# Decoder block on eight cores: both encoder biases directly behind the last cross sums, and the Gram of half 0 in two chunks

## The chip, the cores and the metric

The kernel runs on one Trainium2 chip, on all 8 cores. Each core computes one of the two sequences of the batch (four cores compute the same one). The time is the device time of the slowest core in microseconds (us).

## The reference

The input x has the shape 2 x 512 x 128, with a context of 2 x 77 x 128. Six residual steps follow one another, each on a normalised x:

```
x = x + windowed attention(norm(x))      (16 heads of 8, window of 32)
x = x + cross attention(norm(x), ctx)
x = x + feed-forward(norm(x))            (128 -> 512 -> 128, Gelu)
x = x + linear attention(norm(x))        (causal, gated)
x = x + cross attention(norm(x), ctx)    (with a padding mask)
x = x + expert layer(norm(x))
```

The change touches the expert layer. It reads, with y = norm(x), for one sequence of the batch:

```
base   = y @ W_base + b_base
h_n    = relu(y @ W_enc_n + b_enc_n)              n = 0..7, 32 wide each
recon  = h_n @ W_dec_n + b_dec_n
loss_n = mean((recon - y)^2)                      over all 512 tokens
best   = connected_idx[argmin_n loss_n]
out    = base + relu(y @ W_down_best + b_down_best) @ W_up_best + b_up_best
```

All 512 tokens enter one choice of the expert, so both halves of the sequence must be through the losses before the adapter can begin.

## The kernel before

A core handles its 512 tokens as two halves (b = 0, 1) of 256 tokens, each in two chunks (c = 0, 1) of 128. The halves are staggered: while one is on one engine, the other is on another. Each engine has its own instruction list, written out by hand as a list of calls; engines meet through semaphores (`wait_ge`, `then_inc`). An engine executes its list strictly in that order, so a wait holds back all that is listed behind it. There is no planner. Products accumulate in eight banks, `bank[b][0..3]`, each 128 x 512 in f32.

The loss is not computed from the reconstruction itself. For each chunk, `hx` holds the encoder outputs h (2 x 128), the normalised tokens (128) and a column of ones, and PE (the matrix engine) forms the Gram products of these, 128 x 257 for each group of four experts, accumulated over all four chunks of both halves. DVE (the vector engine) then weighs the Gram with products of the decoder weights (`weigh_gram`, line 963), and PE sums the rest (`losses`).

The steps around the change, with their lines:

- `cross_sums(1, 1, 2)` (line 1341) is the last work of the second cross attention for half 1. ACT (the scalar engine) forms the reciprocal of the sums (`invert_sums`, lines 514 and 516), DVE multiplies (`cross_outputs`, line 867), PE projects (`cross_output`, line 1164, into bank 1), and DVE adds to X (`add_cross`, line 736).
- After that a half has its statistics on DVE (lines 723, 726), Ln and Exp on ACT (`rsqrt_ln`, lines 417 and 420), the normalisation on DVE into `hx` (line 731), two transposes on PE (`transpose_xn`, line 1155, into bank 0) and the ACT copy into `xnT` (`copy_xnT`, line 427).
- `encoder_bias(b)` (line 1463) fills one bank with the bias by a product of one row of ones and the bias, 1 x 512. `encoders(b)` (line 1469) adds the products onto it. `encode(b)` on ACT (line 567) applies the Relu, one instruction for each chunk.
- `gram(b)` (line 1487) has eight PE instructions, four for each chunk. `base(b)` (line 1475) is the base product into bank 3; nothing needs it before the adapter's output is added to it.

On ACT the order is: Relu of half 0, square of half 0 (line 561), Ln and Exp of half 1, copy of half 1, Relu of half 1. On PE each f32 product shows as two instructions.

Of the kernel before, what the change touches and what calls it, by code (L numbers as in the profile page):

```python
# [24 lines left out]
ACT = mybir.ActivationFunctionType  # L25
# [3 lines left out]
P = 128  # L29
NROW = 2  # L30
NB = 2
S = 512
T = S // NB
NC = T // P
# [3 lines left out]
WIN = 32  # L38
# [8 lines left out]
NPAIR = NSTEP // 2  # L47
# [6 lines left out]
NE, EH, ER = 8, 32, 64  # L54
GR = 2 * P + 1
# [35 lines left out]
def decoder_kernel(nc, d, out):  # L91
    with ExitStack() as ctx:
        def sb(name, shape, dt=F32):
            return ctx.enter_context(nc.sbuf_tensor(name, shape, dt))

        def sbs(name, shape, dt=F32):
            return [sb(f"{name}{b}", shape, dt) for b in range(NB)]
# [4 lines left out]
        def sems(name):  # L102
            return [sem(f"{name}_{b}") for b in range(NB)]


        bank = [[ctx.enter_context(nc.psum_tensor(f"bank{b}{i}", [P, 512], F32)) for i in range(4)]
                for b in range(NB)]
# [6 lines left out]
        def w(key, name):  # L114
            tile, where = packs[key]
            lo, hi = where[name]
            return tile[:, lo:hi]
# [9 lines left out]
        ones = sb("ones", [P, P])  # L127
        ones_b = sb("ones_b", [1, P], BF16)
        zeros = sb("zeros", [P, 512], BF16)
        b_enc = sb("b_enc", [1, NE * EH])  # L130
# [13 lines left out]
        xnT = [xnT_row[:, T * b:T * b + WIN + T] for b in range(NB)]  # L144
# [56 lines left out]
        hx = sbs("hx", [P, NC, HX])  # L201
        xsq = sbs("xsq", [P, 1])
        sq_out = [by_sin[b][:, 0, :].rearrange("p (c e) -> p c e", c=NC) for b in range(NB)]
        gram_w = sb("gram_w", [P, 2, GR])
        gram_prod = win_exp[0][:, 1:3, 0:GR]
# [33 lines left out]
        stats_done, lnv_done, rstd_done, xn_done, xnT_ps, xnT_done, biased, out_ps, x_new = (sems(n) for n in  # L239
            ("stats_done", "lnv_done", "rstd_done", "xn_done", "xnT_ps", "xnT_done", "biased", "out_ps", "x_new"))  # L240
# [25 lines left out]
        enc_ps, enc_done, xsq_done, gram_done, down_ps, mid_done = (sems(n) for n in  # L266
            ("enc_ps", "enc_done", "xsq_done", "gram_done", "down_ps", "mid_done"))
        expert_ps, gram_w_done, loss_step, loss_ps, picked, up_part = (sem(n) for n in
            ("expert_ps", "gram_w_done", "loss_step", "loss_ps", "picked", "up_part"))
        GRAM_W = 9  # L270
        CHOSEN, DOWN_W, DOWN_B, UP_W = 5, 8, 9, 11

        block = ctx.enter_context(nc.Block())
# [7 lines left out]
        LN_ATT0, LN_X0, LN_F0, LN_ATT1, LN_GATE, LN_X1, LN_F1 = range(7)  # L281
        ADDED = {LN_ATT0: 0, LN_X0: 1, LN_F0: 2, LN_ATT1: 3, LN_X1: 4, LN_F1: 5}
# [5 lines left out]
        def tok(c):  # L288
            return slice(P * c, P * (c + 1))
# [4 lines left out]
        def halves(t):  # L294

            return t[:, 0:2 * T].rearrange("p (n t) -> p n t", n=2)
# [5 lines left out]
        def norm_target(b, ln, c):  # L302

            return hx[b][:, c, P:2 * P] if ln == LN_F1 else xn[b][:, c, :]
# [105 lines left out]
        def _(act):  # L410
# [153 lines left out]
            def encode(b):  # L564
                act.wait_ge(enc_ps[b], 1)
                for c in range(NC):
                    act.activation(hx[b][:, c, :].rearrange("p (n x) -> p n x", n=2)[:, :, 0:P],
                                   halves(bank[b][1])[:, c, :].rearrange("p (n h) -> p n h", n=2), ACT.Relu
                                   ).then_inc(enc_done[b], 1)

            def middle(b):
# [121 lines left out]
            invert_sums(1, 1)  # L693
            copy_xnT(0, LN_F1)
            encode(0)
            square_x(0)
            rsqrt_ln(1, LN_F1)
            copy_xnT(1, LN_F1)
            encode(1)
            square_x(1)  # L700
            middle(0)
# [5 lines left out]
        def _(dve):  # L707
# [235 lines left out]
            def loss_terms():  # L943

                dve.wait_ge(gram_w_done, GRAM_W)
                for b in HALVES:
# [11 lines left out]
            def weigh_gram():  # L958
                dve.wait_ge(gram_w_done, GRAM_W)
                dve.wait_ge(gram_done[0], 1)  # L960
                dve.wait_ge(gram_done[1], 1)
                for a in range(2):
                    dve.tensor_tensor_reduce(gram_prod[:, a, :], bank[0][(2, 0)[a]][:, 0:GR], gram_w[:, a, :], 1.0, 0.0,
                                             ALU.mult, ALU.add, loss_gram[:, a:a + 1]).then_inc(loss_step, 1)

            def route_table():
# [166 lines left out]
            normalise(1, LN_F1)  # L1133
            loss_terms()
            weigh_gram()
            choose()
            choose_down()
# [7 lines left out]
        def _(pe):  # L1145
# [6 lines left out]
            def transpose_xn(b, ln):  # L1152
                for c in range(NC):
                    pe.wait_ge(xn_done[b], NC * ln + c + 1)
                    mm = pe.transpose(bank[b][0][:, tok(c)], norm_target(b, ln, c), ident)  # L1155
                mm.then_inc(xnT_ps[b], 1)
# [177 lines left out]
            def cross_sums(b, l, r):  # L1334
                lo, hi = part(r)
                if r == 0:
                    pe.wait_ge(sT_done[b], len(FIRST) * (l + 1))
                    pe.wait_ge(sT_last[b], len(LAST) * (l + 1))
                for g in range(NG):
                    pe.wait_ge(xexp_done[b], NPAIR * l + 2 * r + g // 2 + 1)  # L1340
                    mm = pe.matmul(bank[b][0][WIN * g:WIN * (g + 1), 0:T], w("b", "same_head")[0:hi - lo, WIN * r:WIN * (r + 1)],  # L1341
                                   probs[b][0:hi - lo, NG * r + g, :], start=(r == 0), stop=(r == NR - 1))
                if r == NR - 1:
                    mm.then_inc(pv_ps[b], 1)

            def cross_output(b, l):
                pe.wait_ge(xo_done[b], l + 1)
                output(b, w("b", f"wo{l}"))
# [20 lines left out]
            def linear_projections(b):  # L1369
# [7 lines left out]
                if b:  # L1377
                    pe.wait_ge(gram_w_done, GRAM_W)
                else:
# [78 lines left out]
            def encoder_bias(b):  # L1458

                pe.wait_ge(small_in, SMALL)  # L1460
                pe.wait_ge(ones_set, 2)
                pe.wait_ge(x_new[b], ADDED[LN_F1])
                pe.matmul(bank[b][1][:, :], ones[0:1, :], b_enc[0:1, :].unsqueeze(1).broadcast_to([1, NC, NE * EH]),
                          start=True, stop=False, skip_group_check=True)

            def encoders(b):
                pe.wait_ge(xnT_done[b], X_LN[LN_F1])
                for c in range(NC):
                    mm = pe.matmul(halves(bank[b][1])[:, c, :], xnT[b][:, WIN + P * c:WIN + P * (c + 1)], w("e", "w_enc"),
                                   start=False, stop=True, skip_group_check=True)  # L1470
                mm.then_inc(enc_ps[b], 1)

            def base(b):
                for c in range(NC):
                    pe.matmul(bank[b][3][:, tok(c)], xnT[b][:, WIN + P * c:WIN + P * (c + 1)], w("e", "w_base"),
                              start=(c == 0), stop=False, skip_group_check=True)

            def gram(b):

                pe.wait_ge(x_one[b], 1)  # L1480
                if b:
                    pe.wait_ge(gram_done[0], 1)
                for c in range(NC):
                    pe.wait_ge(enc_done[b], c + 1)
                    begin, end = (b, c) == (0, 0), (b, c) == (NB - 1, NC - 1)
                    for a in range(2):
                        mm = pe.matmul(bank[0][(2, 0)[a]][:, 0:GR], hx[b][:, c, GR * a:GR * a + P],  # L1487
                                       hx[b][:, c, P * a:P * a + GR], start=begin, stop=end,
                                       skip_group_check=True)
                mm.then_inc(gram_done[b], 1)  # L1490

            def losses():

                loss = bank[1][0]
                pe.wait_ge(loss_step, 4)
                pe.matmul(loss[:, 0:NE], ones[:, :], loss_bias[:, :], start=True, stop=False, skip_group_check=True)
                for a in range(2):
                    pe.wait_ge(loss_step, 5 + a)
                    mm = pe.matmul(loss[:, 4 * a:4 * a + 4], loss_gram[:, a:a + 1].broadcast_to([P, P]), w("e", "of_expert"),
                                   start=False, stop=True, skip_group_check=True)  # L1500
                mm.then_inc(loss_ps, 1)
# [181 lines left out]
            cross_values(1, 1, 2)  # L1683
            cross_sums(1, 1, 2)
            encoder_bias(0)
            transpose_xn(0, LN_F1)
            cross_output(1, 1)
            encoders(0)
            encoder_bias(1)
            gram(0)  # L1690
            transpose_xn(1, LN_F1)
            base(0)
            encoders(1)
            gram(1)
            losses()
            keep_warm(bank[0][0], 10)
            base(1)
# [116 lines left out]
```

## Time and profile before

| what | value |
|---|---|
| time, median of 3 runs (lowest, highest) | 171.87 us (171.44, 175.17) |
| span of the profiled execution, slowest core (core 3) | 169.4 us |
| spans of the eight cores | 166.5 to 169.4 us |
| median less the profiled span | 2.47 us |
| PE / DVE / ACT / POOL busy | 146.0 / 94.8 / 81.1 / 19.7 us |
| granted PE clock, mean of the cores | 0.958 to 0.980 |

The span goes from the first to the last instruction of a core; the time holds what lies around it too. PE is listed twice in the profile: PE is the matmul side, PEld the loading of the stationary operand, which can overlap it. The ends of matmuls are modelled, so a piece in the timeline can reach a little into the next one; the chain of waits cuts them so that they add up.

### The profile page before, as it was taken

Reading aid. Unit: us, or ns where it says so; the run is one execution under the profiler, and the core shown is the slowest. Engines: PE = TensorE matmul, PEld = TensorE weight load, DVE = VectorE, ACT = ScalarE, POOL = GpSimd, SP = SyncE. Lnnn points to the kernel's source line nnn. Section 1 sums busy time; section 2 is a strip of 40 time slices with the busy share of each in tenths; the row PEclk is TensorE's granted clock in tenths of the full one; section 3 lists DMA queues with packets and bytes.
Section 4 is the critical chain, followed back from the end, with each engine's and each line's share of the span. In section 5 each row is a group of like instructions: output and inputs, shape, how many; then the busy total and the mean of one; then the engine's idle time right before and its main releaser. Section 6 shows DMA issues by size and latency. Waiting matters only on the chain.

```text
span 169.4 us, 3316 instructions; the slowest of 8 cores (166.5 to 169.4 us)
## 1 busy us (share of the span) xinstructions
PE 146.0 (86%) x1316; PEld 101.5 (60%) x1316; DVE 94.8 (56%) x274; ACT 81.1 (48%) x185; POOL 19.7 (12%) x51
## 2 busy tenths in 40 slices
PE   6369999979998799797888798898979999998852
PEld 2056897969877456454767575575754654456622
DVE  0064535396608927672425899916578971441692
ACT  3123704870476346576886775302252859553010
POOL 8300000000010050010010004710101000011030
PEclk9956999999999969999999999999999999999996
DMA  4898810000000000000000000000000000000002
GB/s 74 247 318 306 314 48 0 0 6 0 0 6 0 0 4 0 0 0 4 0 0 0 0 0 6 0 4 4 0 4 0 0 0 2 4 0 0 0 2 62
DMA packets 2737, 5.99 MB, mean 35 GB/s; under 512 B 464, under 2 KB 1633, under 8 KB 2594
## 3 DMA queue, kind: packets, MB, share of 16 engines
q1 hardware_dynamic: 2722, 5.78, 11.0%
q8 instruction: 10, 0.16, 0.4%
q14 instruction: 5, 0.04, 0.1%
HBM read 5.52 MB, written 0.26 MB: 34 GB/s over the span
## 4 chain that ended last, share of the span: by engine, by line
PE 56%; DVE 22%; ACT 12%; DMA 4%; issue 3%; SPq 1%; DVEq 0%
PE bank L1215 8%; PE bank L1160 7%; PE bank L1322 5%; DMA X<-in_x 4%; PE bank L1331 4%; PE bank L1341 4%; DVE shift L855 3%; PE bank L1431 3%; PE bank L1164 3%; PE bank L1487 2%; DVE stats L723 2%; PE bank L1300 2%; PE bank L1155 2%; ACT L412 2%; PE bank L1427 1%
## 5 line engine op out<-in xcount | busy, mean ns | idle before, releaser
L367 POOL TENSOR_TENSOR X<-X,rows 128x256 f32<-128x256 f32 x8 | 5.8, 725 | 115.2 <-DVE xn L731 93.0
L417 ACT ACTIVATE lnv<-mv,eps 128x2 f32<-128x2 f32 x14 | 4.1, 296 | 26.3 <-DVE mv L726 26.2
L1215 PEld LDWEIGHTS bank<-probs,q_win 128*128 128x128 f32 x128 | 15.3, 192 | 2.1 <-ACT probs L454 1.8
L1215 PE MATMUL bank<-probs,q_win 128*128 128x64 f32 x128 | 15.3, 273 | 1.3 <-DVE q_win L779 1.3
L855 DVE TENSOR_REDUCE shift<-bank 128x4 f32<-128x308 f32 x32 | 12.9, 468 | 1.5 <-PE bank L1300 1.5
L1322 PE MATMUL bank<-q_stack,k_stack 100*103 100x256 f32 (+1 forms) x48 | 11.9, 328 | 1.6 <-ACT q_stack L503 1.1
L1150 PE MATMUL bank<-zeros 128*128 128x512 bf16 x36 | 10.7, 449 | 1.3 <-POOL zeros L338 1.3
L846 DVE SCALAR_TENSOR_TENSOR q_stack<-bank,pack_b,q_stack 32x256 fp32r<-32x256 f32 x16 | 6.9, 472 | 8.8 <-ACT q_stack L496 8.7
L1322 PEld LDWEIGHTS bank<-q_stack,k_stack 100*103 100x103 f32 (+1 forms) x48 | 6.7, 167 | 7.9 <-ACT q_stack L503 2.8
L736 DVE TENSOR_TENSOR X<-X,bank 128x256 f32<-128x256 f32 x12 | 5.0, 421 | 11.0 <-PE bank L1164 9.1
L1155 PE MATMUL bank<-pack_a,xn 128*128 128x128 f32 x24 | 6.5, 332 | 5.0 <-DVE xn L731 4.9
L723 DVE BATCH_NORM_STATS2 stats<-X 128x6 f32<-128x128 f32 x24 | 5.8, 285 | 8.3 <-DMA X<-in_x 7.9
L786 DVE TENSOR_REDUCE shift_b<-bank 128x8 bf16<-128x512 f32 x8 | 5.5, 686 | 6.3 <-PE bank L1215 6.1
L1160 PE MATMUL bank<-xnT_row,pack_b 128*128 128x256 f32 x32 | 9.0, 423 | 0.0
L1341 PE MATMUL bank<-probs,pack_b 103*32 103x256 f32 (+1 forms) x96 | 8.9, 407 | 0.0
L1155 PEld LDWEIGHTS bank<-pack_a,xn 128*128 128x128 f32 x24 | 3.3, 147 | 9.3 <-issue 5.3
L509 ACT ACTIVATE probs<-bank,mask_col 103x512 f32<-103x512 f32 (+1 forms) x12 | 7.8, 686 | 1.9 <-PE bank L1322 1.9
L496 ACT ACTIVATE q_stack<-bank,pack_b 128x256 fp32r<-128x256 f32 x16 | 6.7, 483 | 4.0 <-PE bank L1160 3.9
L509 ACT ACTIVATE probs<-bank 103x512 f32<-103x512 f32 (+1 forms) x12 | 6.9, 596 | 3.0 <-PE bank L1322 2.8
L1331 PE MATMUL bank<-probs,vx 103*32 103x256 f32 (+1 forms) x96 | 8.3, 390 | 0.0
L459 ACT ACTIVATE win_exp<-bank 128x512 f32<-128x512 f32 x8 | 4.3, 600 | 7.7 <-PE bank L1221 7.7
L1411 PE MATMUL bank<-probs 128*64 128x256 f32 x64 | 8.0, 387 | 0.0
(204 smaller groups left out, 299.1 us busy)
## 6 DMA issues: line engine op xcount, KB each, us to landing
pack_b<-in_pack_b SPq DMA_DIRECT2D x1, 1272.5 KB, 11.8
pack_e<-in_pack_e SPq DMA_DIRECT2D x1, 782.0 KB, 13.5
pack_a<-in_pack_a SPq DMA_DIRECT2D x1, 709.5 KB, 9.1
pack_c<-in_pack_c SPq DMA_DIRECT2D x1, 514.0 KB, 9.9
pack_d<-in_pack_d SPq DMA_DIRECT2D x1, 481.0 KB, 11.6
pack_a<-in_pack_a SPq DMA_DIRECT2D x1, 400.0 KB, 6.1
pack_m<-in_pack_m SPq DMA_DIRECT2D x1, 328.0 KB, 9.8
w_up<-in_w_up SPq DMA_DIRECT2D x1, 260.0 KB
```

The source lines that it names most:

```text
L509: act.activation(probs[b][0:hi - lo, 2 * p:2 * p + 2, :], halves(bank[b][1 + p % 2])[0:hi - lo], ACT.Exp, bias=mask_col[0:hi - lo, p // 2: ...
L723: dve.bn_stats(stats[b][:, c, :], norm_source(b, ln)[:, c, :]).then_inc(stats_done[b], 1)
L846: dve.scalar_tensor_tensor(q_stack[b][low, g, :], bank[b][g][low, 0:T], w("b", f"bq{l}")[low, g:g + 1], q_stack[b][low, g, :].bitcast(F32) ...
L855: dve.tensor_reduce(shift[b][:, c, g, 0:GH], bank[b][g][:, 0:GK].rearrange("p (h k) -> p h k", k=S2), AX.X, ALU.max).then_inc(xa_max[b], 1)
L1150: pe.matmul(target[:, :], zeros[:, 0:P], zeros[:, :], start=True, stop=True)
L1155: mm = pe.transpose(bank[b][0][:, tok(c)], norm_target(b, ln, c), ident)
L1160: return pe.matmul(target, weights, xnT[b][:, NOW], start=True, stop=True)
L1215: mm = pe.matmul(bank[b][g][:, KEYS * n:KEYS * (n + 1)], q_win[b][:, n, :, :].rearrange("p i q -> p (i q)"), k_win[b][:, g, WIN * n:WIN * ...
L1322: mm = pe.matmul(halves(bank[b][1 + p % 2])[0:hi - lo, n, :], k_stack[l][0:STACK, g, :, :].rearrange("p h s -> p (h s)")[:, lo:hi], q_stac ...
L1331: pe.matmul(bank[b][3][WIN * g:WIN * (g + 1), 0:T], vx[l][0:hi - lo, r, g, :], probs[b][0:hi - lo, NG * r + g, :], start=(r == 0), stop=(r ...
L1341: mm = pe.matmul(bank[b][0][WIN * g:WIN * (g + 1), 0:T], w("b", "same_head")[0:hi - lo, WIN * r:WIN * (r + 1)], probs[b][0:hi - lo, NG * r ...
L1411: mm = pe.matmul(bank[b][g][64 * half:64 * half + 64, q_block(pair, REP * CH)], k_groups[b][:, g, q_block(n, CH)], q_heads[b][:, :, q_bloc ...
```

## The change

The encoder's bias and product move from bank 1 to bank 2 of their half (lines 568, 1463, 1469). The bias waits for the last Exp of the half's cross attention, whose scores were in bank 2, in place of the addition to X. Both biases stand directly behind the last cross sums. The Gram of half 0, and with it the whole Gram, accumulates in banks 1 and 0 of half 0 in place of banks 2 and 0, and waits for the addition to X that reads bank 1. `gram` now does one chunk for each call. The transposes of half 1 stand between the two chunks of half 0. The base product of half 0 moves from before the encoders of half 1 to behind them. No instruction of DVE, ACT, POOL or SP changes its place.

```
+        GRAM_BANK = (1, 0)
...
-                                   halves(bank[b][1])[:, c, :].rearrange("p (n h) -> p n h", n=2), ACT.Relu
+                                   halves(bank[b][2])[:, c, :].rearrange("p (n h) -> p n h", n=2), ACT.Relu
...
-                    dve.tensor_tensor_reduce(gram_prod[:, a, :], bank[0][(2, 0)[a]][:, 0:GR], gram_w[:, a, :], 1.0, 0.0,
+                    dve.tensor_tensor_reduce(gram_prod[:, a, :], bank[0][GRAM_BANK[a]][:, 0:GR], gram_w[:, a, :], 1.0, 0.0,
...
-                pe.wait_ge(x_new[b], ADDED[LN_F1])
-                pe.matmul(bank[b][1][:, :], ones[0:1, :], b_enc[0:1, :].unsqueeze(1).broadcast_to([1, NC, NE * EH]),
+                pe.wait_ge(xexp_done[b], 2 * NPAIR)
+                pe.matmul(bank[b][2][:, :], ones[0:1, :], b_enc[0:1, :].unsqueeze(1).broadcast_to([1, NC, NE * EH]),
...
-                    mm = pe.matmul(halves(bank[b][1])[:, c, :], xnT[b][:, WIN + P * c:WIN + P * (c + 1)], w("e", "w_enc"),
+                    mm = pe.matmul(halves(bank[b][2])[:, c, :], xnT[b][:, WIN + P * c:WIN + P * (c + 1)], w("e", "w_enc"),
...
-            def gram(b):
+            def gram(b, c):
                 pe.wait_ge(x_one[b], 1)
+                pe.wait_ge(x_new[0], ADDED[LN_F1])
                 if b:
                     pe.wait_ge(gram_done[0], 1)
-                for c in range(NC):
-                    pe.wait_ge(enc_done[b], c + 1)
-                    begin, end = (b, c) == (0, 0), (b, c) == (NB - 1, NC - 1)
-                    for a in range(2):
-                        mm = pe.matmul(bank[0][(2, 0)[a]][:, 0:GR], hx[b][:, c, GR * a:GR * a + P],
...
-                mm.then_inc(gram_done[b], 1)
+                pe.wait_ge(enc_done[b], c + 1)
+                begin, end = (b, c) == (0, 0), (b, c) == (NB - 1, NC - 1)
+                for a in range(2):
+                    mm = pe.matmul(bank[0][GRAM_BANK[a]][:, 0:GR], hx[b][:, c, GR * a:GR * a + P],
...
+                if c == NC - 1:
+                    mm.then_inc(gram_done[b], 1)
...
             encoder_bias(0)
+            encoder_bias(1)
             transpose_xn(0, LN_F1)
             cross_output(1, 1)
             encoders(0)
-            encoder_bias(1)
-            gram(0)
+            gram(0, 0)
             transpose_xn(1, LN_F1)
+            gram(0, 1)
+            encoders(1)
             base(0)
-            encoders(1)
-            gram(1)
+            gram(1, 0)
+            gram(1, 1)
             losses()
```

## Rows read from the trace of the kernel before

**Rows 1.** The page: span, busy time of each engine, granted clock in 40 slices.

```profile
span 169.4 us, 3316 instructions; the slowest of 8 cores (166.5 to 169.4 us)
...
PE 146.0 (86%) x1316; PEld 101.5 (60%) x1316; DVE 94.8 (56%) x274; ACT 81.1 (48%) x185; POOL 19.7 (12%) x51
...
PEclk9956999999999969999999999999999999999996
```

**Rows 2.** The chain of waits: start us, us, engine and what it writes, line, count.

```profile
145.42 0.66 PE bank L1164 x4
...
146.17 0.43 DVE X L736
...
149.19 0.71 PE bank L1164 x4
149.90 0.86 PE bank L1469 x4
150.77 1.05 PE bank L1463 x2
151.82 1.93 PE bank L1487 x8
153.75 0.23 PE bank L1155 x2
...
154.53 1.15 PE bank L1469 x4
...
155.70 0.40 ACT hx L567
...
156.23 1.99 PE bank L1487 x8
```

**Rows 3.** The timeline, 147 to 154 us: start, length, instruction, idle time before.

```profile
147.42 1.12 PE L1463 MATMUL bank<-b_enc,ones 1*128 1x512 f32 x2
...
147.99 0.60 DVE L731 TENSOR_SCALAR hx<-X,mv,rstd 128x128 f32<-128x128 f32 x2 [0.60 <-ACT rstd L420]
...
148.47 0.32 PEld L1155 LDWEIGHTS bank<-pack_a,hx 128*128 128x128 f32 x2 [0.76 <-DVE hx L731]
...
149.02 0.39 ACT L427 ACTIVATE xnT_row<-bank 128x256 f32<-128x256 f32 x1 [0.34 <-PE bank L1155]
...
149.19 0.71 PE L1164 MATMUL bank<-pack_b,oT 128*128 128x128 f32 x4 [0.21 <-DVE oT L867]
...
150.81 0.66 ACT L567 ACTIVATE hx<-bank 128x256 f32<-128x256 f32 x2 [1.31 <-PE bank L1469]
...
151.75 0.29 ACT L417 ACTIVATE lnv<-mv,eps 128x2 f32<-128x2 f32 x1
...
152.31 0.60 DVE L731 TENSOR_SCALAR hx<-X,mv,rstd 128x128 f32<-128x128 f32 x2 [1.07 <-ACT rstd L420]
...
153.81 0.61 PE L1475 MATMUL bank<-pack_e,xnT_row 128*128 128x128 f32 x4
154.01 0.38 ACT L427 ACTIVATE xnT_row<-bank 128x256 f32<-128x256 f32 x1 [1.73 <-PE bank L1155]
```

**Rows 4.** The timeline, an earlier normalisation of half 1 and its copy.

```profile
128.59 0.60 DVE L731 TENSOR_SCALAR xn<-X,mv,rstd 128x128 f32<-128x128 f32 x2 [0.60 <-ACT rstd L420]
...
129.62 0.39 ACT L430 ACTIVATE xnT_row<-bank 128x256 f32<-128x256 f32 x1 [1.06 <-PE bank L1155]
```

**Rows 5.** Busy time by stretch, core 3: stretch, length, PE, PEld, DVE, ACT, POOL, clock.

```profile
56.00:58.00 2.00, 1.33 (x8) 0.74 (x7) 1.84 (x6) 0.66 (x2) 0.00 (x0) 1.00 0.00 0
58.00:60.00 2.00, 1.45 (x4) 0.66 (x4) 1.87 (x8) 1.56 (x5) 0.00 (x0) 1.00 0.00 0
60.00:62.00 2.00, 2.00 (x11) 0.93 (x12) 0.20 (x1) 0.98 (x2) 1.72 (x3) 0.61 0.00 0
62.00:64.00 2.00, 2.00 (x6) 1.61 (x6) 0.48 (x1) 0.69 (x2) 0.78 (x1) 0.54 0.03 8
...
147.00:158.30 11.30, 10.41 (x54) 6.66 (x44) 3.99 (x17) 4.63 (x18) 1.45 (x2) 1.00 0.00 0
```

More of the change, by code:

```diff
@@ L1476, in base @@
                               start=(c == 0), stop=False, skip_group_check=True)
-            def gram(b):
+            def gram(b, c):
                 pe.wait_ge(x_one[b], 1)
+                pe.wait_ge(x_new[0], ADDED[LN_F1])
                 if b:
                     pe.wait_ge(gram_done[0], 1)
-                for c in range(NC):
-                    pe.wait_ge(enc_done[b], c + 1)
-                    begin, end = (b, c) == (0, 0), (b, c) == (NB - 1, NC - 1)
-                    for a in range(2):
-                        mm = pe.matmul(bank[0][(2, 0)[a]][:, 0:GR], hx[b][:, c, GR * a:GR * a + P],
-                                       hx[b][:, c, P * a:P * a + GR], start=begin, stop=end,
-                                       skip_group_check=True)
-                mm.then_inc(gram_done[b], 1)
+                pe.wait_ge(enc_done[b], c + 1)
+                begin, end = (b, c) == (0, 0), (b, c) == (NB - 1, NC - 1)
+                for a in range(2):
+                    mm = pe.matmul(bank[0][GRAM_BANK[a]][:, 0:GR], hx[b][:, c, GR * a:GR * a + P],
+                                   hx[b][:, c, P * a:P * a + GR], start=begin, stop=end,
+                                   skip_group_check=True)
+                if c == NC - 1:
+                    mm.then_inc(gram_done[b], 1)
             def losses():
```

## The prediction

> **What bounds the kernel now.** I read the page first. The span is 169.4 us, the matrix engine (PE) is busy for 86% of it, and its granted clock is full in all slices but a few [rows 1]. The runs shown have a median of 171.87 us, so this execution has 2.47 us outside its span; the sum below is made against 169.4 and then gets these 2.47 us. Then I followed the chain of waits through the stretch that the change touches, 147.4 to 158.2 us [rows 2]. The chain stays on PE there: the output product of half 1, the encoders of half 0, a bias product (1.05 us), the eight Gram instructions of half 0 (1.93 us), and the two transposes of half 1. Then it crosses to ACT for the copy, comes back for the encoders of half 1, makes one hop to ACT (Relu), and ends with the Gram of half 1. The timeline of the same stretch [rows 3] shows what PE waited for. It stood idle 0.21 us before the output product (for DVE's oT), about 0.1 us before the encoders of half 1, and 0.57 us before the Gram of half 1. So under 0.9 us of idle time is there to be won. The work itself is the same before and after: the edit removes no product and adds none.
>
> I write B for the bias product, T transposes, O output product, E encoders, G Gram, with the half behind it. Old order: B0, T0, O1, E0, B1, G0 (all), T1, base, E1, G1. New order: B0, B1, T0, O1, E0, G0 chunk 0, T1, G0 chunk 1, E1, base, G1.
>
> **The waits that the edit exchanges.** B now waits for the last Exp of its half in place of the addition to X. The last cross sums, directly ahead of B0 on the queue, need the same Exp of half 1, so nothing is added. B1 could not come early in bank 1, as O1 and the addition to X behind it use that bank up to about 150.4 us; in bank 2 it can. The wait for that addition of half 0 goes to the Gram, which now writes bank 1; it is over at 146.60 [rows 2], before B0 begins. Seven more wait instructions stand in PE's queue, since each Gram chunk repeats them. At least they cost nothing, being handled while the array works or while PE stalls anyway. At most they cost what an unexplained gap of the chain shows: from the Relu's end (156.10) to the Gram (156.23) it is 0.13 us for four waits [rows 2] (155.70 + 0.40 is 156.10), so 0.03 each and 0.2 in all. I take 0, because five of the seven stand behind matmuls in progress or in front of a semaphore that comes later. No DMA, SP or POOL instruction moves, except that POOL's addition for half 1 follows its normalisation; what POOL does next waits for the choice of the expert, behind the losses, so 0.6 us there is hidden.
>
> **Half 0 and O1, later.** B0 runs 147.42 to 148.54 and T0 starts at 148.47, right at its end [rows 3], with hx barely ready. B1 behind it takes its full 1.05 us [rows 2]: nothing hides it. So PE is free at 148.54 + 1.05 = 149.59. T0 behind running work takes 0.23 (as T1 behind G0 did [rows 2]), to 149.82. O1 no longer waits for oT; run without a wait, the same product of half 0 took 0.66 [rows 2], so it ends at 150.48 against 149.90. Of B1's 1.05 us, 0.47 is soaked up (0.21 of idle time, 0.28 in the transposes' slower pace), and 0.58 is left. E0 takes 0.86 behind O1 and ends at 151.34. The Relu starts at 151.39 against 150.81 [rows 3]; xnT of half 0 comes at 149.86 + 0.39 = 150.25, not late.
>
> **G0 chunk 0.** B1 used to cover the Relu. That cover is gone. From the end of E1 to the first Gram instruction it is 156.23 - 155.68 = 0.55 us [rows 2], so PE idles 0.55 and G0 chunk 0 runs from 151.89 for half of 1.93, that is 0.97, to 152.86.
>
> **T1.** On the other side, O1 late by 0.58 makes DVE's addition and statistics late by 0.58, and ACT's Relu and square too. ACT reaches the Ln of half 1 behind them at 151.75 + 0.58 = 152.33, and hx of half 1 starts 0.56 later (151.75 to 152.31 now [rows 3]), at 152.89. From the start of hx to the ACT copy of the transposes, where no other PE work is in the way, it is 1.03 us in two rows (128.59 to 129.62 [rows 4], 147.99 to 149.02 [rows 3]). So PE waits again, about 0.4 us, T1 is done at 153.88, and the copy starts at 153.92 against 154.01 now. The half Gram taken from in front of T1 thus gives 0.09 us and not its 0.97: hx is what is late next.
>
> **G0 chunk 1, E1, G1.** The copy is over at 154.30. PE does G0 chunk 1 meanwhile, 153.88 to 154.85, and so outlasts the copy by half a microsecond. E1 follows with 0.86 (as E0 behind O1), not the 1.15 that it took behind a wait, and ends at 155.71 against 155.68. Base (0.61 recorded [rows 3], and 154.42 - 153.98 = 0.44 beyond T1's end) lies in the 0.55 us of the Relu: free. At its full recorded 0.61 it would outlast it by 0.06. G1 starts at 156.26, 0.03 later than now. All behind it is the same code and moves with it.
>
> The sum, as shifts of PE's milestones against now: end of O1 +0.58 (B1 1.05, less 0.47), start of G0 +0.07 (B1's 1.05 out from behind E0, 0.55 of bared Relu in), end of T1 -0.10 (chunk 1's 0.97 out, the wait for hx and T1's pace at it in), start of E1 +0.32 (chunk 1 0.97 in, the copy's wait out), end of E1 +0.03 (its pace, -0.29), start of G1 +0.03. The seven waits can only add to it, so I take +0.1.
>
> **Bounds.** Lower: B1 cannot be hidden more than the soak plus T0's start at 148.47, so O1 is late by 0.5 at least, and the end moves by -0.05. Upper: B1 1.12, T0 0.51 (148.47 to 148.98, where the 0.21 of idle time before O1 begins) and O1 0.71 at full recorded length from 148.54 [rows 3] make O1 end at 150.88, late by 0.98; T1 then ends at 154.28, chunk 1 takes 1.0 and E1 1.15, which gives 156.43, +0.75, and the waits' 0.2 beside it: +0.95.
>
> **Rivals.**
> 1. Faster: B1 is largely hidden. PE's ends in the records are modelled, its weight side idles 0.76 us before T0 in the same timeline, and O1 waited 0.21. If T0 and O1 kept their times, hx of half 1 would keep its own, the copy would start at 152.31 + 1.03 = 153.34 and not 154.01, and chunk 1 and E1 would end at 153.30 + 0.97 + 0.86 = 155.13: -0.55, 171.3 us. Against it: behind E0 the same B1 held the Gram back for its full 1.05 although the Relu had been done. Chance 0.15.
> 2. Slower, by pace: the new order has three places where PE hands over to a semaphore (Relu, hx twice) and seven more waits. If each piece takes its recorded length and not its pace in a stream, it is the +0.95 above, 172.8 us. It decides where O1 ends past 150.7. For it: E1 took 1.15 behind a wait; against: E0, O1 and T1 in a stream all ran at the short pace. Chance 0.12.
> 3. Slower, by the clock: PE's new idle pieces (0.55 and 0.4 within 2 us, then 0.1 to 0.5 before G1) bring the granted clock down. In 56 to 60 us PE was busy for 1.33 and 1.45 of each 2 us, and then the clock fell to 0.61 and 0.54 of full in the next two stretches, its level of 1.2 GHz for most of it, though PE had work [rows 5]. That costs (0.39 + 0.46) x 2 = 1.7 us of PE time. Here it would fall on chunk 1, E1 and G1, all on the chain: 169.5 + 1.7 + 2.47 = 173.7 us. It decides if the clock is below full before 158.3. Against: 147 to 158.3 now holds 0.89 us of idle time at a clock of 1.00 [rows 5], and the new order adds little to the total. Chance 0.06.
> The Trainium skill's page TensorE: Matmul & The Clock Gate (section "A second HAM failure mode: psum-queue depth-cycling") says that short idle pieces between groups of matmuls can by themselves make the clock swing, which speaks against this change; by that rule the third rival's time would be the result, and the trace agrees at 60 us but not at 154 to 158 us, where similar gaps left the clock at 1.00.
>
> **Numbers.** The forecast case has 0.67: 169.4 + 0.1 + 2.47 = 172.0 us. The range takes in the first rival (171.3, and 0.2 more as the lowest of the three runs before is 0.43 under their median) and the second with a little spread: 171.1 to 173.0. A measurement of this kernel tells about 2% from no change, 3.4 us; no case reaches that, only a clock dip twice as long as the one seen would, so 0.01 faster, 0.97 within, 0.02 slower.
>
> **What would show it.** Right: PE's T0 about 1.0 us behind the end of B0; O1 without an idle piece before it, and ending some 0.6 us later after the last sums; a new idle piece of about 0.55 before the Gram and of 0.4 before T1; no idle piece before E1; and from B0's start to G1's end 10.8 to 10.9 us (now 147.42 to 158.22). Wrong: T0 starting less than 0.8 us behind B0's end (rival 1), E1 longer than 1.1 us or base outlasting the Relu (rival 2), a granted clock under 1 in this stretch (rival 3). The forecast would also fall if ACT had work in another order than listed, so that the Ln of half 1 came before the Relu; the code fixes that order.

## The result and the profile after

The changed kernel took 173.83 us in the median (173.24 to 174.74) against 171.91 us for the kernel before; the ratio is 1.0099, with a 95% interval of 1.0052 to 1.0145. That is above the range of 171.1 to 173.0 us. The interval leaves out 1 and stays under 2%: the kernel is slower, by 1.7 us by the ratio. The time is that of the third rival (173.7 us, chance 0.06), and the sign of that rival shows, a granted clock under 1 in this stretch.

The page of the changed kernel, in the order of [rows 1]: span, busy times, granted clock in 40 slices.

```profile
span 171.8 us, 3313 instructions; the slowest of 8 cores (167.7 to 171.8 us)
...
PE 147.6 (86%) x1309; PEld 104.1 (61%) x1316; DVE 94.9 (55%) x274; ACT 81.2 (47%) x185; POOL 19.8 (12%) x51
...
PEclk9999999999999759999999999999999999956998
```

The one thing that strikes here is the clock. But for a dip near 60 us it is full through the long middle, as before; slices 36 and 37 (150 to 159 us) show 5 and 6, where [rows 1] have 9. It is back after that. The busy times of DVE and ACT differ by 0.1 us at most.

The busy time by stretch of the same core (core 2): stretch, length, PE, PEld, DVE, ACT, POOL, then the clock, the third number from the end.

```profile
148.00:150.00 2.00, 2.00 (x10) 1.00 (x8) 1.03 (x3) 0.84 (x3) 0.72 (x1) 1.00 0.00 0
150.00:152.00 2.00, 1.88 (x7) 1.23 (x5) 1.16 (x5) 0.31 (x2) 0.00 (x0) 0.59 0.00 0
152.00:154.00 2.00, 1.43 (x5) 0.84 (x4) 0.02 (x1) 1.44 (x6) 0.00 (x0) 0.50 0.00 0
154.00:156.00 2.00, 2.00 (x7) 1.62 (x6) 0.58 (x2) 0.47 (x2) 0.72 (x1) 0.50 0.00 0
156.00:158.00 2.00, 2.00 (x8) 1.62 (x8) 0.00 (x0) 0.00 (x0) 0.00 (x0) 0.70 0.00 0
```

The clock falls to the lower of its two levels (0.50, 1.2 GHz) 2.9 us after B0's start at 147.44, as E0 starts, and stays there for about 7 us. Read the column of PE's busy time with it: from 146 to 150 us, ahead of the fall, PE was busy for 2.00 of each 2 us. The one idle piece ahead of the fall is 0.12 us long and stands directly before E0, which waits for the copy. The new idle piece ahead of the Gram (0.57 us, in the third row) comes only when the clock is already down.

The kernel's structure can be compared where the clock did not fall. The chain of waits on core 3 of the changed kernel, whose clock stayed full in this stretch: start, length, engine and line. All lines from 271 on stand one higher than before, later ones up to two.

```profile
145.69 1.91 PE bank L1464 x4
147.60 0.39 PE bank L1156 x2
...
148.53 1.15 PE bank L1470 x4
...
149.70 0.66 ACT hx L568 x2
...
151.21 0.36 DVE hx L732
...
151.61 0.58 PE bank L1156 x2
152.19 0.88 PE bank L1488 x4
153.07 0.86 PE bank L1470 x4
153.93 0.44 PE bank L1476 x4
154.38 0.12 issue
154.50 1.99 PE bank L1488 x8
...
156.66 0.43 DVE win_exp L964
```

And the chain of core 2, where it fell:

```profile
147.51 1.91 PE bank L1464 x4
149.42 0.39 PE bank L1156 x2
...
150.36 2.09 PE bank L1470 x4
...
152.47 0.40 ACT hx L568
...
153.00 2.05 PE bank L1488 x4
155.06 0.43 PE bank L1156 x2
155.48 1.71 PE bank L1488 x4
157.19 0.92 PE bank L1470 x4
158.12 0.44 PE bank L1476 x4
158.56 0.12 issue
158.68 1.99 PE bank L1488 x8
...
160.84 0.43 DVE win_exp L964
```

Everything up to T0 has the same lengths. Then E0 takes 2.09 us for 1.15 and chunk 1 of the Gram 1.71 for 0.88. E1, at the full clock again, takes 0.92 for 0.86. Between them chunk 0 takes 2.05 for some 1.1, which swallows the wait for hx and pushes the end of T1 by another half microsecond. These make 0.94 + 0.5 + 0.83 + 0.06, 2.3 us.

One number sums this stretch up, and serves for all runs below: the time from the start of B0 to the start of DVE's first weighing of the Gram (line 963 before, 964 here), read from the timeline of each core. On core 3 these are 145.62 and 156.66, on core 2 147.44 and 160.84.

| kernel | cores at the lower clock in the stretch | B0 to the weighing, clock full | where it fell |
|---|---|---|---|
| before | 0 of 8 | 10.97 us | |
| changed | 4 of 8 (cores 2, 4, 5, 6) | 11.04 us | 13.37 to 13.41 us |

So the new order by itself costs 0.07 us, and the fall of the clock costs 2.33 to 2.37 us on half of the cores. The time is that of the slowest core, so it can show a fall on any one of eight. It need not show the whole of it: in this execution the slowest core, with the fall, has a span of 171.8 us, and the slowest without one 170.3 (core 0). All cores of both kernels also differ in short dips of the clock elsewhere, which the spans hold too.

### The profile page after: what moved, and what is told of

It reads as the page before. It is cut to its first block, busy times and chain, and to the rows that moved or that the text cites. A ratio compares the mean times of both kernels' runs of the same rounds, so it can differ in the third digit from the quotient of the medians.

```text
span 171.8 us, 3313 instructions; the slowest of 8 cores (167.7 to 171.8 us)
## 1 busy us (share of the span) xinstructions
PE 147.6 (86%) x1309; PEld 104.1 (61%) x1316; DVE 94.9 (55%) x274; ACT 81.2 (47%) x185; POOL 19.8 (12%) x51
## 4 chain that ended last, share of the span: by engine, by line
PE 56%; DVE 23%; ACT 11%; DMA 4%; issue 4%; SPq 1%; DVEq 0%
PE bank L1216 9%; PE bank L1161 6%; PE bank L1323 5%; PE bank L1342 4%; PE bank L1332 4%; DMA X<-in_x 4%; PE bank L1488 3%; DVE shift L856 3%; PE bank L1432 3%; PE bank L1165 2%; PE bank L1156 2%; PE bank L1301 2%; DVE q_win L780 2%; PE bank L1470 2%; DVE stats L724 2%
## 5 line engine op out<-in xcount | busy, mean ns | idle before, releaser
L1323 PE MATMUL bank<-q_stack,k_stack 100*103 100x256 f32 (+1 forms) x48 | 12.6, 345 | 1.9 <-ACT q_stack L504 1.3
L1323 PEld LDWEIGHTS bank<-q_stack,k_stack 100*103 100x103 f32 (+1 forms) x48 | 7.3, 179 | 8.1 <-ACT q_stack L504 2.8
L1151 PE MATMUL bank<-zeros 128*128 128x512 bf16 x33 | 9.9, 455 | 1.5 <-POOL zeros L339 1.3
L1161 PE MATMUL bank<-xnT_row,pack_b 128*128 128x256 f32 x32 | 9.7, 450 | 0.0
```

The costliest lines, as they stand in the source:

```text
L1151: pe.matmul(target[:, :], zeros[:, 0:P], zeros[:, :], start=True, stop=True)
L1161: return pe.matmul(target, weights, xnT[b][:, NOW], start=True, stop=True)
L1323: mm = pe.matmul(halves(bank[b][1 + p % 2])[0:hi - lo, n, :], k_stack[l][0:STACK, g, :, :].rearrange("p h s -> p (h s)")[:, lo:hi], q_stac ...
```

## The experiments

Theory 1: the clock falls because B0 and B1 in a row are 2 us of products that use one row of the array only. Theory 2: the idle pieces and handovers of the new order bring it down. Theory 3: it is a matter of how the stretch lies in time, whatever PE does in it. Ratios are to the kernel before, measured on the same chip beside each run.

**Full rows.** The changed kernel with the bias products over 128 rows; the bias stands in row 0 and the other 127 rows are zero. POOL sets the zeros early in the kernel, and the load of the bias waits for that (both left out here; "...." marks what is left out of a line).

```
-   pe.matmul(bank[b][2][:, :], ones[0:1, :], b_enc[0:1, :]....broadcast_to([1, NC, NE * EH]), ...)
+   pe.matmul(bank[b][2][:, :], ones[:, :], b_enc[:, :]....broadcast_to([P, NC, NE * EH]), ...)
```

> The changed kernel, with the two bias products made over all 128 rows in place of one (weights of ones 128 x 128; the bias stands in row 0 and the other 127 rows are zero), so the result and the length of each product (about 0.5 us each of two pieces) stay the same. Theory 1 (the clock falls because some 2 us of PE's time before T0 keeps only one row of the array at work): no core shows a clock under 1.00 between B0 and the weighing of the Gram; B0's start to the weighing is 11.0 us on all 8 cores; ratio to before about 1.000 to 1.002, 172.0 us. Theory 2 (the new idle pieces and the handovers bring the clock down): the order is unchanged, so about 4 of 8 cores still fall to 0.50, 13.4 us on these, ratio about 1.01. Theory 3 (nothing but the phase of the clock's window against the kernel): as theory 2.

Measured: ratio 1.0005 (0.9978 to 1.0033). B0 to the weighing is 10.89 us on all 8 cores. The stretches of its slowest core (core 4; B0 starts at 148.57):

```profile
148.00:150.00 2.00, 2.00 (x16) 0.85 (x9) 1.25 (x7) 1.19 (x4) 0.18 (x1) 1.00 0.00 0
150.00:152.00 2.00, 1.88 (x11) 1.35 (x10) 0.92 (x4) 0.47 (x2) 0.55 (x1) 1.00 0.00 0
152.00:154.00 2.00, 1.43 (x7) 0.74 (x5) 0.51 (x4) 1.44 (x6) 0.00 (x0) 1.00 0.00 0
```

The clock is 1.00 in each. B0 starts 1.1 us later here than on core 2 of the changed kernel, so the two are compared by their distance from B0: in the 3.9 us that end 2.9 us behind B0's start, PE is busy for 3.80 us on both. The order is the same, the pair of products takes 1.98 us in both, and the idle pieces of 0.12, 0.57, 0.27 and 0.12 us are those of the changed kernel's cores at the full clock, each 0.15 us earlier. Only the rows differ. Theory 2 falls with this run, and the loss of the changed kernel is gone.

**The double in the old order.** The kernel before, with B0 done twice in a row.

```
             encoder_bias(0)
+            encoder_bias(0)
             transpose_xn(0, LN_F1)
```

> The kernel before, with the bias product of half 0 done twice in a row into the same bank (the second overwrites the first); all else in the old order, B1 behind E0. Theory 1: two one-row products in a row are there again, so about half of the cores fall to 0.50 for some 6 us behind them and B0's start to the weighing is about 13 us or more on these, and 11.0 plus 0.5 on the others; ratio about 1.01 to 1.015. Theory 2: the old order has only its own idle pieces (0.21, 0.1, 0.57 us), the clock stays at 1.00, and only the work of the double remains: +0.5 us, ratio 1.003. Theory 3: a few cores may fall, as in any kernel shifted by 1 us.

Measured: ratio 1.022 (1.0116 to 1.0324). Five of 8 cores fell; the others have 11.66 us. It is more than expected: on three of the fallen cores the stretch takes 14.95 us, on two 12.92. The chain of its slowest core (core 5) shows why:

```profile
147.39 1.91 PE bank L1463 x4
...
150.23 2.03 PE bank L1469 x4
152.26 2.00 PE bank L1463 x2
154.27 3.36 PE bank L1487 x8
```

The old order has B1 and the whole Gram on the chain behind E0. B1 and most of the Gram run at the lower clock here: 2.00 us for 1.05 and 3.36 for 1.93. On the two cores with 12.92 us the low clock lasted only 3.4 us. None of the parts of the change is in this kernel, only the pair.

**Its control.** The same place, but the extra product has 128 rows.

```
+            def full_rows():
...
+                pe.matmul(bank[0][1][:, :], ones[:, :], w("a", "cos"), start=True, stop=True)
...
+            full_rows()
             encoder_bias(0)
```

> The control of the run with the double: the kernel before, with one more product of the same length ahead of B0 in the same bank, but over 128 rows (weights of ones, moving operand 128 x 512 from a table). Theory 1: no fall of the clock, +0.5 us (11.5 from B0's extra product to the weighing), ratio 1.003. Theory 2: the same as theory 1 here. Theory 3 (an extra 1 us before T0 moves the stretch against the clock's window): falls on about as many cores as with the one-row double, ratio 1.01.

Measured: ratio 1.004 (1.0003 to 1.0076), no core fell, and from the extra product to the weighing it is 11.86 us on core 0 (147.50 to 159.36), 0.9 more than before and not 0.5. The stretch is shifted as in the run with the double, and nothing falls: theory 3 falls with it as far as a shift alone could have been the cause. Its place in time may still decide which cores fall. The added microsecond was hidden less than I had put down: T0 now starts 2.11 us behind the extra product.

**B1 back behind E0.** The changed kernel with this one part undone.

```
             encoder_bias(0)
-            encoder_bias(1)
             transpose_xn(0, LN_F1)
             cross_output(1, 1)
             encoders(0)
+            encoder_bias(1)
             gram(0, 0)
```

> The changed kernel with one part undone: B1 again between E0 and the Gram of half 0 (in bank 2); the chunks, the place of T1 and the later base product stay. Theory 1: only one one-row product at a time, the clock stays at 1.00 on all cores; the order alone gives: E0 ends as before at +3.35 us from B0's start, B1 covers the Relu, chunk 0 starts where the Gram started, ends 0.96 earlier, T1 waits for hx (ready at +5.3) and its copy starts 0.6 us earlier than before, chunk 1 and E1 behind it end 0.5 earlier than before: 10.45 us from B0 to the weighing against 10.97, ratio about 0.997. Theory 2 and 3: the idle pieces of the new order are there (0.1 before T1, 0.55 before G1), so some cores fall and the ratio is near 1.005 to 1.01.

Measured: ratio 0.9932 (0.9895 to 0.9968), no core fell, 10.34 us from B0 to the weighing on all. It was repeated:

> The run with B1 back between E0 and the Gram once more, in more rounds, to size its gain. By the explanation so far (one one-row product at a time leaves the clock up; the chunks and T1's place are worth 0.63 us): 10.34 us from B0 to the weighing on all 8 cores, no clock under 1.00 there, ratio 0.9965, with an interval that reaches neither 0.990 nor 1.000. If the 0.9932 of the first run is its real value, the gain is not this stretch's alone.

Measured: ratio 0.9957 (0.9929 to 0.9984), again 10.33 to 10.35 us and no core fell. The two ratios stand for 1.2 and 0.7 us; the gain that the stretch shows is 0.63 us, and the first run was probably on the high side. The chain of core 4 of the first run:

```profile
149.20 0.86 PE bank L1470 x4
150.06 1.05 PE bank L1464 x2
151.12 1.06 PE bank L1488 x4
152.18 0.42 PE bank L1156 x2
152.60 0.87 PE bank L1488 x4
153.47 0.86 PE bank L1470 x4
154.33 0.45 PE bank L1476 x4
154.78 0.12 issue
154.90 1.99 PE bank L1488 x8
```

There is no idle piece left from E0 to base. B1 covers the Relu, chunk 0 covers the way to hx of half 1, chunk 1 the copy, base the second Relu. This is the version that beats both kernels: the other parts of the change are a gain of 0.63 us, and moving B1 to the front gives 0.70 us back at the full clock (11.04 against 10.34) and some 3 us where the clock falls.

**Four in a row.** The changed kernel with B0, B1, B0, B1.

> The changed kernel with the pair of bias products done twice (B0, B1, B0, B1: four one-row products in a row, some 4 us). Theory 1 (one-row products do not hold the clock up): all 8 cores, not half, fall to 0.50 behind or within them, and the fall begins closer to B0's start; the extra 2 us of work and a slowed stretch make B0 to the weighing 15 to 17 us on all; ratio about 1.025 to 1.035. Theory 3 (chance of the phase, whatever PE does): about half of the cores again, the others at 13.0 us. A theory by which the number of one-row pieces is without effect and only the idle pieces count expects the same count as in the changed kernel.

Measured: ratio 1.0329 (1.028 to 1.0379). All 8 cores fell; B0 to the weighing is 15.12 to 16.41 us. The fall did not come closer to B0's start on all cores, as I had expected. On cores 0, 1, 5 and 7 it came over 4 us behind it. The low clock lasted 6.8 us, on two cores 10.2 us. With the runs of one and of two in a row this makes a series: 0 of 24 cores with one (before and both runs with B1 behind E0), 11 of 24 with two (changed, its repeat, the double), 8 of 8 with four.

**The changed kernel again.**

> The changed kernel itself, once more, beside the kernel before on the same chip as the runs below. All theories: ratio 1.005 to 1.015; some of the cores at 0.50 behind the two bias products, 13.4 us from B0's start to the weighing on these and 11.04 on the others. If every core stays at 1.00 here, the fall was chance and theory 1 has to go.

Measured: ratio 1.0155 (1.0079 to 1.0231), a little over the range that I gave. Only two of 8 cores fell, one at 13.41 us, one for a shorter time at 12.23 us; the six others have 11.04. The two profiled executions thus differ in which cores fell; that some core fell they have in common. The time of this one can't be put on the fall alone: core 5, with the fall, has a span of 172.7 us, but core 1, at the full clock in this stretch and with more dips ahead of it, has 172.6.

**Shorter products.** The order of the changed kernel with each bias product as one bf16 product over 128 rows, the bias split into three bf16 parts in rows 0, 32 and 64 early in the kernel.

> The order of the changed kernel, with each bias product as one bf16 product over 128 rows: GpSimd splits the bias early into three bf16 parts whose sum is the f32 value, in rows 0, 32 and 64, the rest zero. Each B then should take some 0.25 us in place of 1.05. Theory 1 with the sum of the prediction: the clock stays at 1.00 on all cores, both B lie in PE's time before hx of half 0 is ready, T0 and O1 keep the times of the kernel before, chunk 0 starts 0.5 earlier than there, T1 is bound by hx: B0 to the weighing 10.4 us on all cores, ratio about 0.995. Theory 2 (idle pieces): PE idles more here (0.6 before T0, 0.2, 0.55, 0.4), so cores fall, ratio 1.005 or more.

Measured: each B took about 0.3 us, T0 and O1 kept their old distances, no core fell in this stretch, and on core 0 B0 to the weighing is 10.33 us (149.10 to 159.43). But the four times run from 171.62 to 183.25 us and give no ratio: core 6 was at the lower clock from about 21 to 38 us, far from this stretch. Next to it, with the Gram's second chunk divided around T1:

```
             gram(0, 0)
+            gram(0, 1, (0,))
             transpose_xn(1, LN_F1)
-            gram(0, 1)
+            gram(0, 1, (1,))
```

> The run with the short bias, and the four Gram instructions of half 0's second chunk divided: those of the first four experts before T1, in the idle time before hx of half 1, the other two behind T1. By the sum: chunk 1 behind T1 is 0.48 shorter, E1 follows directly as the copy ends, B0 to the weighing 10.0 us, ratio about 0.992 to 0.993. If the clock's activity falls short with the idle pieces left (theory 2), some cores fall and the ratio is above 1.

Measured: ratio 1.0007 (0.996 to 1.0054), on core 1 10.30 us (146.73 to 157.03) and not 10.0: the shorter chunk 1 only made E1 wait for the copy and run at the slow pace behind the wait (1.13 us). No core fell in the stretch; the early fall was there on core 4, from 22 to 39 us. What causes that one (three small loads in place of one, a wait on SP, the split on POOL) was not tried. So these two runs say that short products do away with the fall here, and nothing on a gain.

**B1 behind E0, full rows.**

> The same order, with both bias products over 128 rows (127 of them zero). If the row count matters only through the clock, and no core falls in this stretch in the run beside it, this one has the same 10.3 us and the same ratio within 0.002. If a single one-row product also costs something, in its own length or by a fall on some core in some run, this one is faster by 0.1 us or more.

Measured: ratio 0.9966 (0.9938 to 0.9994), 10.34 to 10.35 us, no core fell. One product of one row at a time costs nothing that the time or the clock shows. On PE it is a little longer in effect: with full rows T0 starts 0.97 us behind B0 and not 1.05, and there is an idle piece of 0.22 us before T1 in which hx is waited for.

## Why the prediction was wrong

- **The walk along PE's queue held in its end and in most steps.** On the cores at the full clock the order costs +0.07 us; I had walked to +0.03 and taken +0.1. The steps, as distances from B0's start, forecast against core 3 of the changed kernel: Relu of half 0 at 3.97, measured 4.08; first Gram instruction at 4.47, measured 4.61; copy of half 1 at 6.50, measured 6.61; Gram of half 1 at 8.84, measured 8.88. Within it one term was off: O1 was late by 0.32 and not by 0.58 (DVE's addition behind it started 2.91 us after B0's start, against 2.59 before), as the two bias products took 1.98 us together and not 2.17. That is less than the lower bound allowed ("late by 0.5 at least"), and T0 started 0.79 us behind B0's end, just under the mark of 0.8 set for the first rival. But E0 then had to wait 0.12 us for the copy of half 0, which the walk had called not late, and ran its 1.15 and not 0.86, which gave it back. The idle piece before T1 was 0.27 us against 0.4, and base just filled the Relu's time: the chain leads through it, with 0.12 us behind it.
- **The step that failed** is the clock, and it stands in two places. The sum takes "B1 behind it takes its full 1.05 us" as a length alone, with all that follows at the full clock; and the third rival judges the clock by idle time alone ("the new order adds little to the total"). What the runs showed in its place: two such products in a row, with one row each, are followed by the lower clock on 11 of 24 cores, though PE is idle for only 0.12 us from B0 to the fall. That cost 2.33 to 2.37 us on the cores of the changed kernel that fell. In its repeat it was 2.37 and 1.19 us, in the double in the old order 1.3 or 3.3 us. The same pair over 128 rows is followed by no fall. The rows had what was needed to ask: [rows 3] show the form 1*128 1x512, the only product in this stretch with one row. Why one row matters to the clock is not shown, only that it does.
- **The third rival had the right end and the wrong cause.** It blamed the new idle pieces (0.55 and 0.4 us). On all four cores the fall came ahead of them (2.9 to 3.0 us behind B0's start, the first of them at 4.9); the run with full rows has the same idle pieces and no fall; the double in the old order has the fall without them. With the cause wrong, its chance of 0.06 was far too low. Its price of 1.7 us came from a fall of some 3.4 us on one core [rows 5]; here the fall lasted about 7 us and cost 2.37 in the stretch. That 173.7 and the measured 173.83 us agree is luck.
- **The range** took in the first and the second rival and left out the third, which the time then hit. The chance for slower by over 2% was rightly small.
- **The first and second rival** did not come: B1 was not hidden (T0 started 1.91 us behind B0's start, 0.86 later than before), and at the full clock only E0 and T1, each behind a wait, ran longer than in a stream.
- The page TensorE: Matmul & The Clock Gate of the Trainium skill (section "What's actually happening") says that the clock follows how busy PE has been recently. Measured by the profile's busy time, this case agrees only in part: the dip at 60 us follows 4 us with PE busy for 1.33 and 1.45 of 2 us [rows 5], but from 146 to 150 us PE was busy for 2.00 of 2.00 us and the clock fell on core 2 at 150.4 us nonetheless. The run with full rows has the same busy time up to there and 1.00.

## What to carry to other kernels

Cost a moved matrix product by its rows too: products of a bias or a sum that use one row look busy in the profile, but when they are put together the clock can fall behind them, and PE's work that follows on the chain is then at half speed for some microseconds. If they can't be spread out, widen them with zero rows, which cost no time here. And when a change has several parts, time them apart: here a gain of 0.4% lay under a loss.

## What was not expected of the hardware

- Two f32 products of 1 x 128 by 1 x 512 in a row (1.98 us) were followed by a granted clock of 0.50 on 11 of 24 cores, four in a row on 8 of 8, single ones on 0 of 24, and the same pair over 128 rows, 127 of them zero, on 0 of 8. Whether the rows of the stationary or of the moving operand matter can't be told apart, as they are always the same number.
- The fall is not the same on all cores of one execution: on core 2 it began 2.9 us behind B0's start, on cores 0, 1, 3 and 7 not at all, with instructions that stood at the same distances up to that point. Over the three runs with a pair it began 1.8 to 3.4 us behind the start of the pair. So the order alone does not decide which cores fall; what does is not shown here.
- In the f32 form a pair over 128 rows is at least as quick as over one row: 1.98 us recorded for both, and 10.89 us for the stretch against 11.04. The page TensorE: Matmul & The Clock Gate of the Trainium skill has, in the section "Why this matters for your kernels", that a single product over 32 rows takes the same time as one over 128; the runs here show the same from one row to 128, by the 1.98 us of both pairs.
